# Context projection and attention on one core: two context blocks at once in eight banks, six late value units, low halves of x on VectorE

## The edit

Blocks 0 and 1 are loaded and turned together, and the loop over weight chunks feeds eight banks (four key units of each block) and not five. Six value units are late and not four: the last two of the block before the last, and the last block's four. The first four phases have tables of their own. The low halves of x are all made on VectorE (three of five before). In the repeated tables the copies of the value sums come before X14 (ScalarE), and the split W before H (VectorE), in the fifth phase. The first copy into kv_out waits for the stores of all late units but the last.

```diff
 
-TENSOR = orders("S V Q2 O-8 Q3 O-7 F1 F2",
-                "S V O-8 Q2 O-7 F3 Q3",
+TENSOR = orders("S V Q2 O-8 Q3 O-7",
+                "S V O-8 Q2 O-7 Q3",
                 "S V Q2 O-8 Q3 O-7",
                 "S V Q2 O-8 Q3 O-7",
                 "S V Q2 O-8 Q3 O-7")
-SCALAR = orders("K U V S0 S1 S2 S3 S4 S5 S6 F1 S7 F2",
-                "K U V S0 S1 S2 S3 S4 F3 X5 X6 X7 X8 X9 S5 S6 S7 D2",
+SCALAR = orders("K U V S0 S1 S2 S3 S4 S5 S6 S7",
+                "K U V S0 S1 S2 S3 S4 X5 X6 X7 X8 X9 S5 S6 S7 D2",
                 "K U V S0 S1 S2 S3 S4 S5 S6 S7",
                 "K U V S0 S1 S2 S3 S4 S5 S6 S7 X10 X11 X12 X13",
-                "X14 K U V S0 S1 S2 S3 S4 S5 S6 S7 D3")
+                "K X14 U V S0 S1 S2 S3 S4 S5 S6 S7 D3")
 VECTOR = orders("P-9 M H W Z-9 R0 R1 T0 R2 T1 Q2 R3 T2 R4 T3 P-8 R5 T4 Z-8 R6 T5 Y5 Q3 R7 T6 Y6 T7 Y7",
-                "P-7 M H W Z-7 R0 Y8 R1 T0 P-6 R2 T1 Z-6 R3 T2 Y9 R4 T3 Q2 T4 L5 L7 L9 P-5 R5 R6 T5 R7 T6 Q3 T7",
+                "P-7 M H W Z-7 R0 Y8 R1 T0 P-6 R2 T1 Z-6 R3 T2 Y9 R4 T3 Q2 T4 L5 L6 L7 L8 L9 P-5 R5 R6 T5 R7 Q3 T6 T7",
                 "M H W Z-5 R0 R1 T0 R2 T1 Q2 R3 T2 R4 T3 P-4 R5 T4 Z-4 R6 T5 Y10 Q3 R7 T6 Y11 T7",
-                "P-3 M H W Z-3 R0 R1 T0 Y12 R2 T1 Q2 R3 T2 R4 T3 P-2 R5 T4 Z-2 R6 T5 Y13 Q3 R7 T6 L10 T7 L12",
-                "P-1 Z-1 Y14 M L14 H W R0 R1 T0 R2 T1 Q2 R3 T2 R4 T3 P0 R5 T4 R6 T5 Q3 R7 T6 T7 Z0")
-POOL = orders("W N0 N1 N2 N3 N4 N5 N6 N7 F1 F2",
-              "W N0 N1 N2 N3 N4 L6 L8 N5 N6 N7 F3",
-              "W N0 N1 N2 N3 N4 N5 N6 N7",
-              "W N0 N1 N2 N3 N4 N5 N6 N7 L11 L13",
-              "W N0 N1 N2 N3 N4 N5 N6 N7")
+                "P-3 M H W Z-3 R0 R1 T0 Y12 R2 T1 Q2 R3 T2 R4 T3 P-2 R5 T4 Z-2 R6 T5 Y13 Q3 R7 T6 L10 T7 L11 L12",
+                "P-1 Z-1 Y14 L13 M L14 W H R0 R1 T0 R2 T1 Q2 R3 T2 R4 T3 P0 R5 T4 R6 T5 Q3 R7 T6 T7 Z0")
+POOL = orders("W N0 N1 N2 N3 N4 N5 N6 N7", "W N0 N1 N2 N3 N4 N5 N6 N7", "W N0 N1 N2 N3 N4 N5 N6 N7",
+              "W N0 N1 N2 N3 N4 N5 N6 N7", "W N0 N1 N2 N3 N4 N5 N6 N7")
+TENSOR_FIRST = orders("S Q2 Q3 F1 F2", "S Q2 F3 F4 Q3", "S V Q2 Q3 F5", "S V Q2 Q3")
+SCALAR_FIRST = orders("S0 S1 S2 S3 S4 S5 S6 F1 S7 F2",
+                      "S0 S1 S2 S3 S4 F3 X5 X6 X7 X8 X9 F4 S5 S6 S7 D2",
+                      "K U V S0 S1 S2 S3 S4 S5 S6 S7 F5",
+                      "K U V S0 S1 S2 S3 S4 S5 S6 S7 X10 X11 X12 X13")
+VECTOR_FIRST = orders("M H R0 R1 T0 R2 T1 Q2 R3 T2 Q3 R4 T3 R5 T4 R6 T5 Y5 R7 T6 Y6 T7 Y7",
+                      "M H R0 Y8 R1 T0 R2 T1 Q2 R3 T2 Y9 R4 T3 T4 L5 L6 L7 L8 L9 R5 R6 T5 R7 Q3 T6 T7",
+                      "M H W R0 R1 T0 R2 T1 Q2 R3 T2 R4 T3 Q3 R5 T4 R6 T5 R7 T6 T7 Y10 Y11",
+                      "M H W R0 R1 T0 Y12 R2 T1 Q2 R3 T2 R4 T3 Q3 R5 T4 R6 T5 Y13 R7 T6 L10 T7 L11 L12")
+POOL_FIRST = orders("N0 N1 N2 N3 N4 N5 N6 F1 N7 F2", "N0 N1 N2 N3 N4 F3 F4 N5 N6 N7", "W N0 N1 N2 N3 N4 N5 N6 N7 F5",
+                    "W N0 N1 N2 N3 N4 N5 N6 N7")
 SYNC = orders("A C1 B", "A G-2 B", "A B", "A C2 B", "A G-1 B")
 TENSOR_END = orders("O152 V156 V157 O153 E158 O154 E159 O155 O156 O157 O158 O159")[0]
...
+    LATE_UNITS = [(BLOCKS - 2, u) for u in (2, 3)] + [(BLOCKS - 1, u) for u in range(VU)]
+    LATE = (CC + VU) * BLOCKS - len(LATE_UNITS)
+
     def first_unit(kind, j):
 
+        if j == BLOCKS - 1 and kind == "K":
+            return LATE - CC
         if j < 2:
             return CC * j if kind == "K" else 2 * CC + VU * j
         return (CC + VU) * j + (CC if kind == "V" else 0)
 
-    LATE = first_unit("V", BLOCKS - 1)
+    FIRST = [(j, m) for j in range(2) for m in range(CC - 1)] + [(0, CC - 1), (1, CC - 1)]
+
+    def key_unit(j, m):
+
+        return FIRST.index((j, m)) if j < 2 else first_unit("K", j) + m
+
+    def turn_no(j, u):
+
+        return 2 * u + j if j < 2 else TU * j + u
+
+    def value_number(j, u):
+
+        return LATE + LATE_UNITS.index((j, u)) if (j, u) in LATE_UNITS else first_unit("V", j) + u
...
-        def load_first_half(half):
+        def load_first_halves(half):
             c0 = half * CK // 2
-            for i in range(I):
-                sp.dma_start(ctx_raw[i * SQ:(i + 1) * SQ, 0, :, c0:c0 + CK // 2],
-                             ctx_v[i][:, 0:TB // SQ, c0:c0 + CK // 2]).then_inc(first_loaded[half], DMA)
-
-        load_first_half(0)
+            for j in range(2):
+                n0 = j * TB // SQ
+                for i in range(I):
+                    sp.dma_start(ctx_raw[i * SQ:(i + 1) * SQ, j, :, c0:c0 + CK // 2],
+                                 ctx_v[i][:, n0:n0 + TB // SQ, c0:c0 + CK // 2]).then_inc(first_loaded[j][half], DMA)
+
+        load_first_halves(0)
         load_weights(range(0, 2))
-        load_first_half(1)
+        load_first_halves(1)
         load_weights(range(2, 4))
-        load_block(1)
         load_weights(range(4, 8))
         load_block(2)
         load_weights(range(8, 11))
...
 
         def values_out(j):
-            for u in range(VU):
+            for u in early_units(j):
                 value_out(j, u)
 
         for u in range(TU):
-            context_high(0, u)
+            for j in range(2):
+                context_high(j, u)
             split_weights(WK[2 * u:2 * u + 2])
-        for u in range(TU):
-            context_high(1, u)
-        for m in range(CC - 1):
-            keys_out(0, m)
-        split_weights(WV[0:4])
-        keys_out(0, CC - 1)
-        split_weights(WV[4:8])
-        for m in range(CC):
-            keys_out(1, m)
+        split_weights(WV[0:6])
+        for j, m in FIRST[0:2]:
+            keys_out(j, m)
+        split_weights(WV[6:8])
+        for j, m in FIRST[2:]:
+            keys_out(j, m)
         values_out(0)
         for u in range(TU):
             context_high(2, u)
...
         for u in range(TU):
-            turn_context(0, u)
-            context_low(0, u)
+            for j in range(2):
+                turn_context(j, u)
+            for j in range(2):
+                context_low(j, u)
             split_weights(WK[2 * u:2 * u + 2])
-        next_context(1)
         split_weights(WV)
         next_context(2)
...
 
         for k in range(KC):
             pe.wait_ge(w_split, k + 1)
-            for m in range(CC):
-                keys_part(0, m, k)
-        keys(1)
+            for j, m in FIRST[:BANKS]:
+                keys_part(j, m, k)
+        for j, m in FIRST[BANKS:]:
+            for k in range(KC):
+                keys_part(j, m, k)
         values(0)
...
+            table = order[r]
+            if k < len(TENSOR_FIRST) and order is not SYNC:
+                table = first[k]
+            elif order is VECTOR and k == PHASES - 1:
+                table = VECTOR_LAST
+            for kind, off in table:
...
                         if k >= 1:
                             read_probs(2 * k - 2)
                             read_probs(2 * k - 1)
-                        if k == 3:
...
-            def xt_low_part(b, c):
-                pool.wait_ge(xt_high, CC * b + c + 1)
-                nc.gpsimd.tensor_tensor(x_t[:, 1, c, :], x_turned[b % XT][:, c, :], x_t[:, 0, c, :].bitcast(F32),
-                                        ALU.subtract).then_inc(xt_low_odd, 1)
-
-            for c in (1, 3):
-                xt_low_part(0, c)
             for k in range(PHASES):
-                for kind, index in steps(POOL, k):
...
                 act.wait_ge(pv_done, n + 1)
+                if n > 0:
+                    act.wait_ge(ot_low_first, n // 2)
                 if n == 0:
-                    project["wait_stored"](act, project["units"])
-                else:
-                    act.wait_ge(ot_low_first, n // 2)
...
+                if b == 2 and c == 0:
+                    dve.wait_ge(project["unit_done"], project["units"])
                 if b >= XT:
                     dve.wait_ge(out_turned, CC * (b - XT) + c + 1)
...
-            for c in (0, 2, 4):
+            for c in range(CC):
                 xt_low_part(0, c)
             copy_q(0)
             copy_q(1)
...
                 i = place[kind, n]
                 if i < 2:
-                    pe.wait_ge(project["unit_copied"], LATE - CC + i)
+                    pe.wait_ge(project["unit_copied"], LATE - BANKS + (i - LATE) % BANKS + 1)
...
                 b, g = divmod(n, CC)
                 clear_bank("Q", n)
                 for c in range(CC):
-                    if g == 0 and c % 2 == 0:
-                        pe.wait_ge(xt_low_even, 3 * b + c // 2 + 1)
-                    elif g == 0:
-                        pe.wait_ge(xt_low_odd, 2 * b + c // 2 + 1)
+                    if g == 0:
```

More of the change, by code:

```diff
@@ L163, in project_context @@
     w_high, w_split = sem("w_high"), sem("w_split")
-    first_loaded = [sem(f"first_loaded{i}") for i in range(2)]
+    first_loaded = [[sem(f"first_loaded{j}{i}") for i in range(2)] for j in range(2)]
     c_loaded = [sem(f"c_loaded{i}") for i in range(2)]
@@ L189, in first_unit, with early_units @@
```

(81 more changed lines are left out.)

13 lines of the change are left out of this document (6 added, 7 removed).

## What the kernel has to compute

```python
q = heads(x @ to_q_w)                      # x: 32 x 512 x 640, 20 heads of 32
k, v = heads(ctx[:, :77] @ to_k_w), heads(ctx[:, :77] @ to_v_w)   # ctx: 32 x 77 x 1024
p = softmax(q @ k.T / sqrt(32))            # per batch and head, 512 x 77
out = merge(p @ v) @ to_out_w + to_out_b + x
```

## Baseline

| what | before |
|---|---|
| median of 3 executions | 1777.72 us (1776.17 to 1778.12) |
| profiled execution, its own time | 1777.74 us |
| its span | 1775.9 us |
| PE busy over the span | 1727.6 us (97%) |
| DVE busy, ACT busy, POOL busy | 1260.9, 1081.8, 699.0 us |
| PE, DVE, ACT, POOL busy in 500 to 1000 us | 495.82, 412.58, 351.44, 226.19 us |
| PE busy in 300 to 350 us and in 350 to 400 us | 41.91 and 42.95 us |
| granted clock in the same two stretches | 0.93 and 0.86 of full |

### One profiled run, no edit

How to read it: one execution, slowest core, us unless ns; L and a number is a source line. 1 busy time by engine, 2 the same in 40 slices (tenths; PEclk the granted TensorE clock), 3 DMA queues, 4 the chain that set the end, 5 groups by cost and what they waited for, 6 DMA issues and landing times.

```text
span 1775.9 us, 38827 instructions
## 1 busy us (share of the span) xinstructions
PE 1727.6 (97%) x13536; PEld 1369.4 (77%) x13536; DVE 1260.9 (71%) x2459; ACT 1081.8 (61%) x5676; POOL 699.0 (39%) x878
## 2 busy tenths in 40 slices
PE   7999999799999999999999999999999999999998
PEld 7999998567777777777777777777777777777776
DVE  5322122678888888888888888888888888888874
ACT  4322112667676767676766767676767676766762
POOL 0111112444444444444444444443544444444441
PEclk9999999989999999999999999999999999999999
DMA  9543112679898989898979797979798979797964
GB/s 223 162 115 103 62 46 68 184 197 225 221 226 218 234 216 238 213 238 218 236 208 241 212 235 211 239 214 238 207 244 205 246 204 245 208 244 209 240 179 111
DMA packets 310768, 354.43 MB, mean 200 GB/s; under 512 B 40328, under 2 KB 195142, under 8 KB 310574
## 3 DMA queue, kind: packets, MB, share of 16 engines
q1 hardware_dynamic: 239758, 298.05, 63.3%
q10 hardware_dynamic: 66528, 41.30, 10.7%
q0 software_dynamic: 4288, 12.62, 2.1%
HBM read 173.07 MB, written 178.81 MB: 198 GB/s over the span
## 4 chain that ended last, share of the span: by engine, by line
PE 75%; DVE 12%; ACT 8%; issue 2%; DMA 1%; SPq 1%; POOL 0%; DVEq 0%; ACTq 0%; POOLq 0%
PE p_ring L1043 26%; PE p_ring L957 22%; PE p_scores L966 7%; PE p_bank L430 7%; ACT probs L739 7%; PE p_bank L411 6%; PE p_ring L1000 6%; DVE x_t L864 3%; DVE turned L829 2%; DVE neg_first L806 1%; DVE out_blocks L881 1%; DVE x_turned L859 1%; DVE x_turned L873 1%; ACT o_t L758 1%; DVE neg_second L809 1%
## 5 line engine op out<-in xcount | busy, mean ns | idle before, releaser
L693 POOL TENSOR_TENSOR probs<-probs,rsum 128x308 f32<-128x308 f32 x640 | 446.8, 700 | 405.1 <-DVE rsum L821 400.3
L957 PE MATMUL p_ring<-x_t,wq_split 128*128 128x512 f32 x2400 | 591.6, 398 | 12.5 <-ACT kv_out L750 5.7
L957 PEld LDWEIGHTS p_ring<-x_t,wq_split 128*128 128x128 f32 x2400 | 448.2, 190 | 169.1 <-ACT kv_out L750 59.6
L1043 PE MATMUL p_ring<-o_t,wo_split 128*128 128x512 f32 x2400 | 573.5, 391 | 2.6 <-DVE o_t L845 2.6
L1043 PEld LDWEIGHTS p_ring<-o_t,wo_split 128*128 128x128 f32 x2400 | 447.9, 188 | 115.2 <-ACT kv_out L750 14.3
L739 ACT ACTIVATE probs<-p_scores,neg_first 128x77 f32<-128x77 f32 x1280 | 393.9, 365 | 18.4 <-DVE neg_second L809 18.4
L739 ACT ACTIVATE probs<-p_scores,neg_second 128x77 f32<-128x77 f32 x1280 | 401.8, 448 | 0.0
L829 DVE STREAM_TRANSPOSE turned<-probs 128x384 f32<-128x384 f32 x640 | 355.4, 555 | 30.7 <-POOL probs L693 29.8
L739 ACT ACTIVATION_READ_ACCUMULATOR probs<-p_scores,neg_second 128x1 f32 x1280 | 375.2, 331 | 0.0
L739 ACT ACTIVATION_READ_ACCUMULATOR probs<-p_scores,neg_first 128x1 f32 x1280 | 316.3, 247 | 0.0
L750 ACT ACTIVATE kv_out<-p_ring 128x512 f32<-128x512 f32 x79 | 46.9, 594 | 365.9 <-PE p_ring L1000 358.8
(11 more groups left out here) (46 smaller groups left out, 1276.0 us busy)
## 6 DMA issues: line engine op xcount, KB each, us to landing
p_scratch<-turned SPq DMA_DIRECT2D x158, 768.0 KB, 5.3
probs_t<-p_scratch SPq DMA_DIRECT2D x316, 256.0 KB
out<-out_blocks SPq DMA_DIRECT2D x126, 320.0 KB, 6.3
x_raw<-in_x ACTq DMA_DIRECT2D x124, 320.0 KB, 7.3
probs_t<-p_scratch SPq DMA_DIRECT2D x158, 104.0 KB
ctx_raw<-in_ctx SPq DMA_DIRECT2D x32, 256.0 KB, 7.6
k_sb<-k_scratch SPq DMA_DIRECT2D x32, 192.5 KB, 6.3
v_sb<-v_scratch SPq DMA_DIRECT2D x158, 38.5 KB
```

The source lines that it names most:

```text
L693: nc.gpsimd.tensor_tensor(heads_of(t), heads_of(t), rsum[:, n % 2, t, :].unsqueeze(2).to_broadcast([P, HG, N_TXT]), ALU.mult).then_inc(pro ...
L957: last = nc.tensor.matmul(bank_of("Q", n)[:, :], wq_s[:, w, c, g * P:(g + 1) * P], x_t[:, a, c, :], start=c == 0 and i == 0, stop=c == CC ...
L1043: last = nc.tensor.matmul(bank_of("O", n)[:, :], wo_s[:, w, c, k * P:(k + 1) * P], o_t[b % 2][:, o, c, :], start=c == 0 and i == 0, stop=c ...
```

## Forecast, written ahead of the run

TensorE, busy for 97% of the span, was taken to set the pace of stage one and nearly all of stage two. Start 3, late units 6.5, first phases 4 and steady phases 4 us sum to 17.5 us: 1760 us, between 1751 and 1769.

## On the chip

New time over old: 0.9756, so faster.

The changed kernel takes 1734.21 us (1733.95 to 1734.39), the kernel before 1777.92 us in the same comparison. The ratio is 0.9756, with a 95% interval from 0.9739 to 0.9773, so 43.7 us are won. The forecast was 1760 us, with a range of 1751 to 1769: the sign was right, and the gain was two and a half times as large as forecast.

The account below looks back on a forecast made before the run.

Parts of the forecast that it names:

- The steady phases: Repeated phases of stage two: new orders address short waits for value-sum copies (5.7 us) and their split (2.6 us); 4 us won.
- VectorE's two more subtractions a batch: Steady phases: VectorE takes over two subtractions per batch and, busy for 412.58 of 500 us, has room.
- strongest way to a slower kernel: VectorE's added subtractions, about 0.7 us each, delay TensorE once every five phases; with two units not hidden, about 1785 us.
- The late units: Two more value units take 7.0 us out of stage one into first phases, mostly free there: 6.5 us won.
- The first phases: Start of stage two: the wait for GpSimd's half of x and the last late unit's store give 4 us together.
- the 2.1 us for GpSimd's half of x: First phases: TensorE's 2.1 us wait for GpSimd's half of x goes; part of the 4 us.
- the store of the last late unit: First phases: this store, 5.66 us on the chain, is issued earlier or no longer waited for; part of the 4 us.
- The start: First weight products: stalls and a value-weight wait go, against a later TensorE start; net 3 us won.
- The later start: Start: the second block's half, 0.5 MB loaded before the first weights, starts TensorE some 2.4 us later.
- the wait of 1.9 us for the value weights: Start: TensorE's 1.9 us wait for the value weights should also go.
- the 3.3 us read as stalls on weights: Start: about 3.3 us of the first 240 products' 32.07 us are weight stalls, which eight banks should hide.
- The order of the copies: Steady phases: new orders address waits for value-sum copies (5.7 us, 16 times) and split (2.6 us, 14 times); part of 4 us.

## Looking back

### Why the prediction was wrong

The main cause of the measured gain of 43.7 us is the steady part of the kernel: three changes of the repeated orders alone (low halves of x on VectorE, the copy of q one place earlier, the copies of the value sums first), put into the kernel before, took it from 1778.55 to 1747.24 us, 31.3 us, of which 24.4 us lie in the steady phases. The prediction gave these phases 4 us. A steady phase is one from the sixth on; every five of them (a round) repeat the same orders.

- **The steady phases, forecast 4 us, measured 24.4 us.** This step failed, and it is 20 us of the 26 us by which the forecast missed. It summed up the waits that the profile lists for TensorE, for the copies and the split of the value sums (8.3 us over the whole run), and took half. Two things were left out. First, a gap of 0.36 us between the halves of the scores, once in every five phases, that the profile labels "issue" (5.3 us in all): it was a wait for the copy of q, since with that copy alone moved one place earlier the gap went and 9.8 us were won. The prediction gave this move, which stands in the diff, no term. Second, time that stands in no list of waits: the first q product of a batch took 3.94 us for 3.56 us, and counted as busy. The distance from scores to scores shows all of it: 90.04 us for five phases against 5 x 17.64 = 88.20 us, 1.84 us lost, in each of 15 rounds 28 us, where the listed waits of the same stretch come to 11.1 us. Measuring the round against its cleanest phase would have given the room.
- **VectorE's two more subtractions a batch (those of GpSimd's low halves of x), forecast as added load that has room.** Wrong in sign. They made VectorE's load smaller: its busy time fell from 1260.9 to 1249.5 us, and its low halves of x from 121.8 us for 96 to 112.4 us for 160. Beside GpSimd's subtractions VectorE took 3.75 us for three, alone 3.06 us for five. With GpSimd's low halves alone moved to VectorE, the kernel took 1763.75 us, 14.8 us less. With spare subtractions put on GpSimd beside VectorE's in the changed kernel, whose result nothing reads, it took 1757.38 us, 23.2 us more. GpSimd stood idle for 1.97 us behind the spare work, so its own later work was not what held VectorE up. The prediction's strongest way to a slower kernel, about 1785 us, was that the added subtractions overload VectorE in its tightest phase. It had the same sign wrong: VectorE was freed of a neighbour, not loaded.
- **The late units, two more of them moved out of stage one into the first phases of stage two, forecast 6.5 us, right in mechanism.** With four late units and not six the changed kernel took 1742.65 us, so the two moved units gave 8.4 us, their 7.04 us and a little more. From the first late unit to the sixth phase it took 96.7 us without them and 96.4 us with them, so they filled time in which TensorE waited. The forecast held back half a microsecond for a cost that was not there.
- **The first phases, forecast 4 us, measured 10.4 us** (107.1 us from the first late unit to the sixth phase before, 96.7 us with four late units). 6.4 us came with the three changes of the orders, 4.0 us with the first four phases' own tables and the shorter wait for stores. Both waits that the forecast named went: the 2.1 us for GpSimd's half of x, and the store of the last late unit (5.66 us on the chain before). What it left out: the low halves themselves, as moving GpSimd's share to VectorE alone made this stretch 3.6 us shorter, and the clock. The granted clock was at the lower of its two levels for 24 us between 280 and 400 us before and for 10 us after, worth some 2 us on the chain by an estimate from the lengths of the products. The longest wait of this stretch before, 4.65 us for a low half of x from VectorE, is not explained by the slowed subtractions: with them alone moved it was still 3.84 us, and in the changed kernel with four late units 3.69 us. In the changed kernel, with six late units, it is gone.
- **The start, forecast 3 us, measured about 1 us** (1.2 us from the kernel before to the changed one, 0.9 us from the kernel with the three changes of the orders to the changed kernel with four late units). The later start was sized well (2.4 us forecast, 2.46 us measured: the first product at 12.30 for 9.84 us), and the wait of 1.9 us for the value weights went. The term that failed is the 3.3 us read as stalls on weights, which eight banks should hide. Only 1.4 us of them went (32.07 to 30.66 us for the 240 products, where 28.8 us is clean), and most were no stalls on weights: before, the first 29 products took 6.16 us up to 16 us, though the weights for 30 of them were ready at 10.52 us; after, 17 took 3.70 us up to the same 16 us. By an estimate at 0.12 us a product, that slow beginning cost 2.7 us before and 1.7 us after, so 1.0 of the 1.4 us came from starting later into it, and about 0.4 us from the eight banks. Why the products are slow until 16 us stays open: the profile's row reads a granted clock of 1.00 there.
- **The order of the copies**, part of the 4 us above, gave 8.6 us by itself where the listed waits were 3.2 and 2.6 us in the same stretch. The phase in which they stand took 18.44 us for 17.64 us, 0.8 us more, of which the list had 0.41 us.

TensorE's busy share hid the steady loss: it was busy for 495.82 of 500 us, 0.8% idle, while a round was 2.1% above clean, since a stretched product counts as busy. The Trainium skill's page Perfetto Trace Analysis, section Identifying the Most-Contended Engine, calls matmul busy time a poor measure of how near a kernel is to its best, and gives as its reason that pipelined instructions look smaller in the trace. This trace agrees that the measure is poor, by the 0.8% against 2.1%; here it erred by counting waits as work.

### What to carry to other kernels

When an engine sets the pace in a loop, compare the period of the loop with its cleanest part (17.64 us a phase here), and don't add up listed waits: here they showed 11 us of 28 us. Before a piece of work is given to GpSimd to relieve VectorE, look at what VectorE does at the same time: two subtractions handed over made VectorE's remaining three take longer than all five. A short stage that waits for other engines (here the first phases) can take displaced work of the pacing engine for nothing: two units out of stage one gave 8 us. Check what a "stall" waits for before pricing it: here the weights were there, and the products were slow.

### What the runs showed of the hardware

VectorE and GpSimd slow one another when both subtract with two operands in SBUF. VectorE's subtraction of 512 columns of x takes 0.68 us at the median in the changed kernel (160 of them), and 1.28 to 1.44 us in the kernel before (96). GpSimd's takes 1.6 us in the mean in the kernel before, where two take 3.00 us beside VectorE's three; its like for the value sums takes 1.29 us. With spare subtractions put on GpSimd at the same time, five of VectorE's took 4.79 us for 3.06 us.

One pair can still be seen in the changed kernel, in the fifth phase of a round, on the timelines of GpSimd (797 to 806 us) and VectorE (801 to 805 us):

```profile
801.83 1.29 POOL L734 TENSOR_TENSOR o_t<-kv_out,o_t 128x512 fp32r<-128x512 f32 x1 [6.30 <-ACT o_t L783]
```

```profile
802.44 1.23 DVE L891 TENSOR_TENSOR x_t<-x_raw,x_t 128x512 fp32r<-128x512 f32 x1
```

VectorE's ends at 803.67 us, 0.55 us behind GpSimd's at 803.12 us, and alone it needs 0.61 us. So it got hardly anywhere in the 0.68 us in which both ran: it looks blocked, not slowed. GpSimd's kept its 1.29 us.

The Trainium skill's page SBUF — State Buffer, section SBUF: two separate sides, says that the two engines share a pair of ports that one instruction holds to its end while the other is blocked, and that an instruction of VectorE with two inputs in SBUF takes part in this against one of GpSimd that reads SBUF. This pair agrees with it, by its 0.55 us.

The changed kernel's round is still 0.17 us above clean (88.37 for 88.20 us), and the excess lies in that fifth phase. Whether this pair causes it was not tried.

In the changed kernel TensorE's granted clock was at its lower level for 10 us of the first phases, right behind a wait of 3.85 us: the 64 score products that begin at 350.65 us took 3.71 us, where they take 2.02 us at the full clock.
